# Issuing every Q-weight load from ScalarE's queue instead of alternating between two queues

**Profiler page.** How to read it: one execution, slowest core, us unless ns; L and a number is a source line. 1 busy time by engine, 2 the same in 40 slices (tenths; PEclk the granted TensorE clock), 3 DMA queues, 4 the chain that set the end, 5 groups by cost and what they waited for, 6 DMA issues and landing times.

```text
span 6469.4 us, 80168 instructions; the slowest of 8 cores (6423.4 to 6469.4 us)
## 1 busy us (share of the span) xinstructions
PE 4442.2 (69%) x20715; PEld 1928.5 (30%) x20715; DVE 1817.1 (28%) x4169; ACT 1449.8 (22%) x2628; POOL 664.8 (10%) x1061
## 2 busy tenths in 40 slices
PE   2218999999999995656556556355555558788777
PEld 1113444444444442212212112122222223333333
DVE  4431111111111112243343343455433322222222
ACT  4430000000000001222222222133444432222222
POOL 0021111111111111122122122000000000000000
PEclk9999999999999998878878888566655569899998
DMA  3332222232222224344344344211111134444444
GB/s 131 124 114 89 84 86 88 78 93 88 81 90 86 84 88 151 121 135 152 115 137 150 118 136 144 97 50 40 50 50 40 50 112 139 149 146 143 145 134 140
DMA packets 518300, 687.08 MB, mean 106 GB/s; under 512 B 60129, under 2 KB 390881, under 8 KB 517857
## 3 DMA queue, kind: packets, MB, share of 16 engines
q1 hardware_dynamic: 303586, 413.42, 20.2%
q10 hardware_dynamic: 191232, 193.02, 9.9%
q0 software_dynamic: 23040, 75.52, 3.4%
HBM read 606.22 MB, written 75.50 MB: 105 GB/s over the span
## 4 chain that ended last, share of the span: by engine, by line
PE 45%; DMA 20%; DVE 15%; ACT 10%; issue 7%; ACTq 1%; SPq 1%; DVEq 1%; POOL 1%; POOLq 0%
PE p2p L87 28%; DMA qw<-w_attn 9%; ACT a4e L80 5%; PE f5b L87 5%; PE f5a L87 5%; DMA f5f<-ffn_wT 4%; DMA d3x<-xT_all 3%; DVE d3b L80 2%; DVE statc L80 2%; PE a4po L87 2%; DVE d3r L80 2%; PE qp L87 2%; PE a4pt L87 1%; DVE a4o L80 1%; ACT p1n L80 1%
## 5 line engine op out<-in xcount | busy, mean ns | idle before, releaser
L87 PE MATMUL p2p<-xn_fm,p2b 128*128 128x512 bf16 x8192 | 1828.0, 386 | 147.6 <-DVE p2b L80 141.5
L87 PEld LDWEIGHTS p2p<-xn_fm,p2b 128*128 128x128 bf16 x8192 | 807.6, 99 | 1167.8 <-issue 238.5
L87 PE MATMUL qp<-xno,qb 128*128 128x512 bf16 x2048 | 534.7, 414 | 339.0 <-DVE qb L80 174.3
L87 PE MATMUL f5a<-ofm,f5pb 128*128 128x512 bf16 x2048 | 546.6, 391 | 235.3 <-DVE f5pb L80 220.5
L87 PE MATMUL f5b<-xno,f5fb 128*128 128x512 bf16 x2048 | 539.2, 386 | 23.4 <-DVE f5fb L80 22.8
L87 PE MATMUL a4po<-a4a,a4e 128*128 128x129 bf16 x2304 | 331.6, 270 | 295.6 <-ACT a4e L80 283.0
L80 DVE CAST p2b<-p2w 128x256 bf16<-128x256 f32 x512 | 152.1, 297 | 1336.7 <-PE p2p L87 1217.1
L80 ACT ACTIVATE p2o<-p2p,battn 128x512 bf16<-128x512 f32 x128 | 88.2, 689 | 1901.0 <-PE p2p L87 1891.5
L80 DVE CAST d3b<-d3x 128x512 bf16<-128x512 f32 x512 | 344.5, 673 | 290.7 <-DMA d3x<-xT_all 206.6
L87 PEld LDWEIGHTS qp<-xno,qb 128*128 128x128 bf16 x2048 | 199.8, 104 | 668.8 <-issue 509.0
L80 ACT ACTIVATE a4e<-a4t 128x128 bf16<-128x128 f32 (+3 forms) x616 | 258.5, 420 | 605.1 <-DVE a4t L80 545.2
(11 more groups left out here) (109 smaller groups left out, 3291.7 us busy)
## 6 DMA issues: line engine op xcount, KB each, us to landing
d3x<-xT_all SPq DMA_DIRECT2D x512, 256.0 KB, 3.9
p2w<-w_attn ACTq DMA_DIRECT2D x512, 128.0 KB, 2.1
p2w<-w_attn SPq DMA_DIRECT2D x512, 128.0 KB, 2.1
f5f<-ffn_wT ACTq DMA_DIRECT2D x512, 128.0 KB, 2.7
f5p<-w_proj SPq DMA_DIRECT2D x512, 128.0 KB, 2.8
qw<-w_attn SPq DMA_DIRECT2D x256, 128.0 KB, 2.6
qw<-w_attn ACTq DMA_DIRECT2D x256, 128.0 KB, 2.3
p1x<-x_full ACTq DMA_DIRECT2D x32, 512.0 KB, 5.1
```

The lines of the kernel that those rows point to most:

```text
L87: return getattr(self.e, method)(*args, **kw)
```

**Old kernel.**

| what | value |
|---|---|
| times of two runs | 6465.53 and 6773.22 us |
| time of the profiled execution | 6470.95 us |
| its span, slowest core | 6469.4 us |
| spans of the eight cores | 6423.4 to 6469.4 us |
| mean granted TensorE clock, both dies | 0.851 |
| TensorE matmul busy | 4442.2 us (69%) |
| VectorE, ScalarE, GpSimd busy | 1817.1, 1449.8, 664.8 us |
| `qw` loads issued by SyncE / by ScalarE | 256 / 256 |
| first `qw` load to last `qp` cast | 2489.1 to 4019.2 us |

**Task.**

```python
xn = _layernorm(x)
q, k, v = split(xn @ w_attn + b_attn)             # w_attn 4096 x 12288
attn = softmax(mask(q @ k.T / 128 + alibi)) @ v @ w_proj + b_proj
hit = softmax(xn @ centroids.T / 0.1) > 0.01      # 8192 tokens x 64 clusters
ffn = where(any(hit, 1) & any(hit, 0)[assign], xn @ weight.T + bias, 0)
out = x + attn + ffn
```

**Patch.** Inside the Q pass, loads for even slots move from SyncE's queue to ScalarE's. Slots, semaphores, casts and matmuls stay as they are, and so do the `d3x` loads on SyncE.

```diff
                             for kc in range(NKC):
                                 s = (fp_ * NKC + kc) % 6
                                 ce = casters[s]
-                                qeng, qch = ((SY, wsq[s]) if s % 2 == 0
-                                             else (AC, aq2[s]))
+                                qeng, qch = (AC, wsq[s] if s % 2 == 0
+                                             else aq2[s])
                                 qeng.dma(qch, wt[s][:],
                                          w_attn[kc * 128:(kc + 1) * 128,
                                                 fp_ * 256:fp_ * 256 + 256],
```

**Outcome.** The kernel now needs 1.3% more time.

The changed kernel is slower: the ratio to the kernel before is 1.0129, 95% interval 1.0105 to 1.0152. It took 6542.88 to 6559.44 us, against 6459.28 to 6481.54 us before. All times, ratios and traces here are of executions in which no die was held at a lower clock, save the trace of the kernel with the one-element loads. On 6465 us the ratio is about 83 us.

The account below looks back on a forecast made before the run. The prediction took ScalarE's chain of weight-load waits, about 2.2 us a pair, to bound the Q pass. Longer pairs cost 60 to 100 us, earlier cluster tiles gain some 50: a loss of about 30 on 6470, 6500 us, range 6430 to 6575.

Parts of the forecast that it names:

- The mechanism: In a Q pass, the even load issued ahead of the odd one lengthens ScalarE's chain of load waits, 0.35 to 0.5 us a pair.
- the direction: Whole kernel: a loss of 10 to 50 us, about 30 on 6470.
- one term of the sum: Q passes: the loss from longer pairs, 90 to 130 us, taken as 60 to 100 us after part is absorbed.
- Part is absorbed where TensorE itself is late: Q passes: TensorE's lateness, 32 matmuls in 9.87 us, cuts the loss from 90 to 130 us to 60 to 100 us.
- the uncut estimate: Q passes: 0.35 to 0.5 us more a pair over 256 pairs, 90 to 130 us, before any absorption.
- The gain: Freed SyncE loads six cluster tiles in the cluster pass's tail, taking about 3.5 us off each of 15 passes, some 50 us.
- The rival: Q passes: other long weight loads and slow matmuls after them go too; about 6420 us, no chance of its own given.

**Why the prediction was wrong.**

The prediction forecast a loss of 30 us; the measured one is about 83 us, ratio 1.0129 (1.0105 to 1.0152). The mechanism and the direction were right, and one term of the sum was mis-sized. The stage alternates 16 Q passes, which load and cast 32 weight slices each, with 16 cluster passes, which load tiles of `xT_all` (the cluster tiles) on SyncE's queue. Before, the first six tiles of a cluster pass stood on that queue behind weight loads and left late in the Q pass (late tiles); after the change they leave some 20 us ahead of it (early tiles). A pair is two weight slices, an even one cast by VectorE and an odd one cast by ScalarE.

**The main cause.** In a Q pass, ScalarE casts every second weight slice, and its next load is issued as that cast begins; the next cast waits for this load. That string of loads sets the pace. The change put another load's issue in front of it on ScalarE's queue. From cast to cast the median went from 2.37 to 2.84 us. The links before and after, as medians over all pairs of the eight cores, were: first issue after the cast 0.02 and 0.07 us, second issue behind the first 0 and 0.36, issue to landing 2.16 and 2.22, landing to cast 0.19 in both. So 0.42 of the 0.47 us are the later issue. Turning round just the two issues of a pair, with all loads on the one queue, brought the ratio from 1.0129 to 0.9928 (0.9904 to 0.9952), with the cluster tiles early in both. One 4-byte load in front of the odd load, in the kernel before and with nothing else changed, cost 1.38% (1.0138, 1.0100 to 1.0176). All loads on one queue with the cluster tiles loaded as late as before cost 2.21% (1.0221, 1.0190 to 1.0252). So the loss is shown to be the order of issue on ScalarE's queue, and an issue in front is most of it even without the 128 KB.

The Trainium skill, "DMA: Bandwidth & Descriptors", section "Issuing engines are not separate DMA queues", says that loads from all issuing engines run on the same 16 DMA engines, and that several issuers save only the time to initiate a load, "usually small relative to the DMA itself". The runs agree with the first part where the cluster tiles are early: one queue with the odd load first has a ratio of 0.9928, two queues 0.9926. With the tiles late, one queue still cost 25 us more in the Q passes (783.1 us against 757.7), in one profile each. The initiation is small here as well (0.33 us against a landing 2.1 us after issue), but it stood in the chain once a pair.

**The step that failed: "Part is absorbed where TensorE itself is late".** The prediction took 90 to 130 us for the longer pairs and cut this to 60 to 100, because 32 matmuls had taken 9.87 us in one stretch of the kernel before, 2.47 us a pair. None of it was absorbed. With all loads on the one queue and the cluster tiles kept as late as before, the 16 Q passes took 890.0 us against 757.7: 132 us more, just over the uncut estimate. Of these, 115 us lie between the first and the last ScalarE cast of a pass and the rest at its ends; turning round the two issues took 106.9 us back. The chain of waits of the kernel before, in that very stretch, shows why:

```profile
2729.47 2.05 DMA qw<-w_attn
...
2731.72 2.23 DMA qw<-w_attn
...
2734.15 2.38 DMA qw<-w_attn
...
2736.74 2.75 DMA qw<-w_attn
...
2739.68 0.41 ACT qb L80
...
2740.23 1.04 PE qp L87 x4
```

While TensorE worked off its 32 matmuls, the loads went on landing every 2 to 3 us. TensorE was done with them at 2730.01 + 9.87 = 2739.88 us; the pass's last cast began at 2739.68 us and its matmuls at 2740.23 us. The lateness had been worked off before the end, and the end of the pass was set by the last load. That was the rule: on the six cores whose trace of the kernel before has every matmul, TensorE had finished all earlier matmuls before the last cast ended in 79 of 96 passes, and in the others it was at most 1.1 us late. A late engine absorbs a delay only if it is still late where the stage ends.

**The gain was sized rightly, in part by luck.** The prediction took 50 us for the cluster tiles that no longer collide with the weights. Holding SyncE by its old waits in the changed kernel, which makes the tiles late again, cost 49.6 us in the Q passes. But the 50 us were read from the kernel before, and there, where pairs are shorter, loading the tiles early was worth 70.9 us. So the sum is 132 - 50 = 82 us, where the prediction had 80 - 50.

**The rival did not come about.** It was that other long waits would go as well and the kernel would end near 6420 us. The tiles' wait went, but every pair had grown. Loading the tiles early in the kernel before, without the longer pairs, does bring a ratio of 0.9926 (0.9895 to 0.9958), about 6417 us on 6465.

**It is not the clock.** Busy time in one Q pass of the slowest core, by engine, then granted clock, DMA share and GB/s, before and after:

```profile
2693.60:2744.50 50.90, 35.12 (x128) 12.79 (x128) 8.12 (x26) 9.69 (x22) 0.58 (x1) 0.85 0.36 106
```

```profile
2710.70:2761.80 51.10, 31.89 (x128) 11.59 (x128) 8.12 (x26) 9.63 (x23) 0.58 (x1) 0.93 0.28 83
```

TensorE was granted more after the change (0.93 against 0.85, means between its levels of 1.2 and 2.4 GHz), and its 128 matmuls took 31.89 us against 35.12. The pass did not get shorter. (The pass of before is one of the longer ones: on that core they average 784.8 / 16 = 49.1 us, on the core of after 848.6 / 16 = 53.0 us.)

**What to carry to other kernels.**

When an engine issues a load and then waits for it, everything issued ahead of that load on the same queue lengthens its loop: issue the load that the issuer itself waits for first, or leave the others on another queue. Look also at what stands behind a queue's blocked issues: here six tile loads stuck behind the weight loads left together late in the Q pass, and that cost 50 to 71 us. Before counting a delay as absorbed by a late engine, check that this engine is still late where the stage ends.

**What the runs showed of the hardware that was not expected.**

The time to issue a load hardly grew with its size: 0.25 us for 4 bytes, 0.33 us for 128 KB, and 0.33 us for a cluster tile of 256 KB. The second of two loads issued back to back by ScalarE took 0.45 us to issue in place of 0.33, and landed 2.22 us after its issue where the first took 2.10 us (medians over all pairs of the kernel after). With the odd load first, the second issue took 0.40 us. Why the second issue is longer was not tried.
